# One transformer layer on one core: another fixed order of the stages on every engine

### What does this kernel compute?

```python
q = split_heads(x @ Wq.T + bq); k = ...; v = ...          # of layernorm(x)
q, k = rope(q), rope(k)
att = softmax(where(tril, q @ k.T / sqrt(8), -inf)) @ v
x = x + _layernorm(att @ Wo.T + bo)
logits = x @ gate_W.T + gate_b; top1 = argmax(logits)      # of layernorm(x)
inter = relu(x @ wi_W.T + wi_b + (x @ lora_A[top1].T) @ lora_B[top1].T)
x = x + _layernorm(inter @ wo_W.T + wo_b)
```

### Which lines change?

All four strings of `ORDER` are replaced by others with the same letters in the same numbers. What TensorE waits for before it writes `bench[0]` or `bench[1]` was written out by hand for the old order; now a small table, `emptied`, keeps for each bank the semaphore that says that its last content has been read, and the next stage in the order that takes the bank waits for that. V waits in addition, at the first round of a piece, for the piece's values. The diff has all four strings; of the bookkeeping it shows the parts of F, T and the first stages of E, and the other stages of E change in the same way.

```diff
--- before.py
+++ after.py
@@ -106,23 +106,23 @@
 
 ORDER = {
     "PE":
-        "01001WW1WWWWTTTTWWWBSSSSVSSVSTSTVTVTBSSFSFSVSSFVSSVSSVSTSTVSTSTSVFSBSSVSVSFSSVSVSSVFSVSESVSSVSTS"
-        "VSTESVSSTVSETSVSSBSSVSVESSVSESVSFSSVESVSSVSESSVSVSESSVFSESSVSVSESSVSVSVSFSVSTVETVTETBSSFESFSSVSF"
-        "SVSVSSVSSTSVSVSSTESVESSVSTSVSSVTSVSSVSFESVESSVESSVEESSVSESVSFSSEVSBSSVSVSFSVSSVESSVSTSVSVSSTVSSV"
-        "STSVSSTESVESSVSVSSEFVESSVESSVEESSVSESVSFSSEVSSVESSVSVSSVSFSVSSBSSVESVESSVSTSVSTSVSSVSTSVESSVESSV"
-        "ESSVESESSVSVSESVSSVSETSSVSVSESVSSVSVSSVSESVESSVSSVESSVSESSVSVSESSVSVSESBSSESVSVSESVSVSESVSSEVSSV"
-        "SVSSVSSEVESSVSSVESSVESSVESSVESSVSESVSSEVSSVSESVSESVSSVSSVSSVESSVESSVSSVESSVESSVESSVESSVSESSVSVV",
+        "00011FWTTTWWTBWSFWWWWFSS1WSSVSTTSSVTTBSSVFSSVFSSSFVVSSVSTTSVSTTSSVVSFESBSSVSFSVSESFESSVVVSSVSTVS"
+        "SETSSVSETSSVSSVVSETSVSSBSSVVSSFESSVVSSESSVTSSVVSSVSEESSVSTESSVVSSVSETSESSVSVSVSSTVSSBESSVVSSEFSV"
+        "SVSSEFVSSESSVVSSESSVVSSEESVSSTSVSVSSETSVSSVESVSSTSVSETSSVVSSVFSVSSBSSVSEFSVSESVSSVFESSVVSSESSVVS"
+        "SVTSSESVSSEETSSVSVSSVSESVSTESSVESVSSVSTSVSSVSESVSFESVSSVVSSVEFSSBSSVVSSESSVVSSESSVVSSEESVSSVSSFE"
+        "SVSESVSSVSVSSTESVSSVSSVSVSVSSTESVSTESSVVSSTVSSEVSSESSVVSSESVSSEESVSSVVSSBSSEVSESVSESVSSVSVSSVSSV"
+        "SESVSESSVSVSVSSEVSSESSVVSSESSVVSSEESSVSESVSVSSEVSESVSSVSSVSSVSESSVESSVVSSVESSESSVVSSESVSSEESVVV",
     "DVE":
-        "NN010N01G01GF1NGGGGTGBGGGGVGTVTBFFGGFFGGGVGTTFBVFGGGGGGFEVLTEFETEBEVEEEFEEEVFGGGGGGFETFETVETETBF"
-        "EFGGGGFETFETEEGTGVTEFEEEEEEFGBGGGVFEFEETGTGTETEEEEFVEEEEEFGEGGEGEFBEEVEGTGTETEEEEEEETVEEEEEEEEEB"
-        "EEVEEEEEEEEEEEEEVEEEEEEEEEEEEEV",
+        "N010N0GG10FGGFGTG1GGBFGG1FGTGTGFGBFNFVVGGFFGTGTGGFBEGGFEVFEFEVEGETGEEVTGLEBFEGGGNTEGVEGTEEEVTEET"
+        "EBEEEFEGGEGGEFFEVTEETEGTGTEEFBEEVFEEGEFGVGGEETEGTEEETEEETEFFEEGVFGEBVEEGGEEEGFEGGEETEETTVEETEEEE"
+        "BEEEEEEEEEVEEEEEEEEEEEEEEEEEVVE",
     "ACT":
-        "GGGTTTXXGGXXXGXXTXTXXXXXXGGXXXGXXTXXTXXXXXXXXXXGGXXGXXXXXXTXXXXTXXXXXXXXXXXXXXXXXXXXXXXXXXXXXXGX"
-        "XXXXXXXXXXXXXXXXXXXXXXXGXXXXXXXXXXXXXXXXXXXXXXXXXXXXXXXXXXXGXXXXXXXXXXXXXXXXXXXXXXXXXXXXXXXXXXXX"
-        "XXXGXXXXXXXXXXXXXXXXXXXXXXXXXXXXXXXXXXXXXXXXXXXXXXXXXXXXXXXXXXXXXXXXXXXXXXXXXXXXXXXXXXXXXXXXXXXX"
+        "GGGTTTGXGXXXGXXTTXXXXXGXXGXXGXXXTXXTXXXXGXXXXXXGGXXXXXTXXXXXXXTXXXXXXXXXXXXGXXXXXXXXXXXXXXXXXXXX"
+        "XXXXXXXXXXXXXXXXXXXXGXXXXXXXXXXXXXXXXXXXXXXXXXXXXXXXXXXXXXXXXXXXXXGXXXXXXXXXXXXXXXXXXXXXXXXXXXXX"
+        "XXXXXXXXXXGXXXXXXXXXXXXXXXXXXXXXXXXXXXXXXXXXXXXXXXXXXXXXXXXXXXXXXXXXXXXXXXXXXXXXXXXXXXXXXXXXXXXX"
         "XXXXXXXXXXXXXXXXXXXXXXXXX",
     "POOL":
-        "NNNMMMMMMMMMMMMMMMMMMMMMMEMMEMMMMMMMMEEMMEMMMMEMMEMMEMMEMMEEMMMMEMMEEMMMMEEEMMMMEEEMMEMM",
+        "NMMMMMMMMMNMMMMMMMMMEEMMMMMMMMMMEMMNEEMMMMMMEMMEEMMMMEMMEEMMMMEMMEMMEMMEMMEEMMMMEEEMMMME",
 }
 
 
@@ -251,9 +251,12 @@
 
         block = ctx.enter_context(nc.Block())
 
+        def bench_of(i, k):
+            return 1 - k % 2 if i < SPLIT else 0
+
         def turned_at(i, k):
 
-            return (score_banks[k] if i == 0 else bench[1 - k % 2 if i < SPLIT else 0][:, :]).bitcast(BF16)
+            return (score_banks[k] if i == 0 else bench[bench_of(i, k)][:, :]).bitcast(BF16)
 
         def turned_to(i, k):
             tile = 2 * i + k // 2
@@ -380,15 +383,25 @@
                                bias=wib_s[:, f:f + 1]).then_inc(ta.sem, 1)
 
 
+
+        emptied = {}
+
+        def take(b):
+
+            if b in emptied:
+                nc.tensor.wait_ge(*emptied[b])
+            return bench[b]
+
+        def take_again(b, own):
+
+            return bench[b] if emptied[b] == own else take(b)
+
         def f_pe(i):
             pe, fd_, fp_, turn = nc.tensor, fd[i % 2], fp[i % 2], i // 2
-            m, xn, xnT = bench[1 if i == 1 else 0], xn_[:, i % 2, :, :], xnT_[:, i % 2, :]
-
-
-            if i == 2:
-                pe.wait_ge(fd[0].sem, fd[0].at(0, "v"))
-            if i > 1:
-                wait_rows(pe, i - 1, 3)
+            b, xn, xnT = 1 if i == 1 else 0, xn_[:, i % 2, :, :], xnT_[:, i % 2, :]
+
+            m = take(b)
+            emptied[b] = (fd_.sem, fd_.at(turn, "xnT"))
             pe.wait_ge(fd_.sem, fd_.at(turn, "xb"))
             for t in range(2):
                 mm = pe.transpose(m[:, t * P:(t + 1) * P], xn[:, t, :], ident[:, :])
@@ -397,12 +410,16 @@
             if i == 0:
                 pe.wait_ge(w_in, 4 * 16)
             pe.wait_ge(fd_.sem, fd_.at(turn, "xnT"))
+            m = take_again(b, (fd_.sem, fd_.at(turn, "xnT")))
+            emptied[b] = (fd_.sem, fd_.at(turn, "qkb"))
             for t in range(2):
                 mm = pe.matmul(m[:, 2 * D * t:2 * D * (t + 1)], xnT[:, t * P:(t + 1) * P], wqkv_s[:, 0:2 * D],
                                start=True, stop=True)
             mm.then_inc(fp_.sem, 1)
             yield
             pe.wait_ge(fd_.sem, fd_.at(turn, "qkb"))
+            m = take_again(b, (fd_.sem, fd_.at(turn, "qkb")))
+            emptied[b] = (fd_.sem, fd_.at(turn, "v"))
             for t in range(2):
                 mm = pe.matmul(m[:, t * P:(t + 1) * P], xnT[:, t * P:(t + 1) * P], wqkv_s[:, 2 * D:3 * D],
                                start=True, stop=True)
@@ -412,16 +429,10 @@
         def t_pe(i):
             pe = nc.tensor
             for k in range(NTS):
-                if 0 < i < SPLIT and k >= 2:
-                    wait_rows(pe, i, k - 2)
-                elif i >= SPLIT and k:
-                    wait_rows(pe, i, k - 1)
-                elif i == 1:
-                    pe.wait_ge(fd[1 - k].sem, fd[1 - k].at(0, "v"))
-                elif i:
-                    if i == 2 and k == 0:
-                        wait_rows(pe, 1, 2)
-                    pe.wait_ge(fd[i % 2].sem, fd[i % 2].at(i // 2, "v"))
+                if i:
+                    b = bench_of(i, k)
+                    take(b)
+                    emptied[b] = (out_act if by_scalar(i, k) else out_dve, rows_by(by_scalar(i, k), i, k))
                 if k == 0:
                     pe.wait_ge(gd.sem, gd.at(i, "s"))
                     wait_copy(pe, i, "q2")
@@ -434,15 +445,20 @@
                 yield
 
         def e_pe(j):
-            pe, m = nc.tensor, bench[1]
-            cols = 2 * j * P
-
+            pe, cols = nc.tensor, 2 * j * P
+
+            def turn(*, after, out):
+
+                own = (ed.sem, ed.at(j, after))
+                pe.wait_ge(*own)
+                m = take_again(1, own)
+                emptied[1] = (ed.sem, ed.at(j, out))
+                return m
 
             if j == 0:
                 pe.wait_ge(w2_in, 8 * 16)
-                wait_rows(pe, SPLIT - 1, 2)
-            else:
-                pe.wait_ge(ed.sem, ed.at(j - 1, "fb"))
+            m = take(1)
+            emptied[1] = (ed.sem, ed.at(j, "y"))
...
@@ -639,6 +654,8 @@
                     pe.wait_ge(probs_ready, 2 * r.n + 2)
                     if r.last:
                         pe.wait_ge(masked, MASKED[r.n])
+                    if r.opens:
+                        pe.wait_ge(fd[r.p % 2].sem, fd[r.p % 2].at(r.p // 2, "v"))
                     if r.begins and r.p:
                         pe.wait_ge(mixed_out, 2 * (r.p - 1) + r.bank + 1)
                     for j in range(2):
```

More of the change, by code:

```diff
@@ L452, in e_pe @@
             yield
-            pe.wait_ge(ed.sem, ed.at(j, "y"))
+            m = turn(after="y", out="yT")
             for t in range(2):
@@ L457, in e_pe @@
             yield
-            pe.wait_ge(ed.sem, ed.at(j, "yT"))
+            m = turn(after="yT", out="ab")
             for t in range(2):
@@ L462, in e_pe @@
             yield
-            pe.wait_ge(ed.sem, ed.at(j, "hb"))
+            m = turn(after="hb", out="hT")
             for t in range(2):
@@ L467, in e_pe @@
             yield
-            pe.wait_ge(ed.sem, ed.at(j, "hT"))
+            m = turn(after="hT", out="lg")
             for t in range(2):
@@ L472, in e_pe @@
             yield
-            pe.wait_ge(ed.sem, ed.at(j, "u3"))
+            m = turn(after="u3", out="umT")
             for k in range(2):
@@ L479, in e_pe @@
             yield
-            pe.wait_ge(ed.sem, ed.at(j, "umT"))
             if j == 0:
@@ L483, in e_pe @@
             for f in range(FC):
+                if f % 2 == 0:
+                    m = turn(after=("umT", "h1")[f // 2], out=("h1", "h3")[f // 2])
                 hidden, half_bank = slice(f * P, (f + 1) * P), m[:, 2 * P * (f % 2):2 * P * (f % 2 + 1)]
-                if f == 2:
-                    pe.wait_ge(ed.sem, ed.at(j, "h1"))
                 pe.matmul(half_bank, wi_s[:, hidden], hT[:, :], start=True, stop=False)
@@ L492, in e_pe @@
                     yield
-            pe.wait_ge(ed.sem, ed.at(j, "h3"))
+            m = turn(after="h3", out="fb")
             for t in range(2):
```

### Where does the old version spend its time?

The page is one execution under the profiler, slowest core; times in us unless marked ns, Lnnn a source line. Parts: engine busy times, 40 slices in busy tenths (PEclk is TensorE's granted clock), DMA queues, the critical chain, the costliest instruction groups (busy, mean ns, idle before and its releaser), DMA issues.

```text
span 386.0 us, 10380 instructions
## 1 busy us (share of the span) xinstructions
PE 344.9 (89%) x4309; PEld 177.5 (46%) x4309; DVE 221.3 (57%) x780; ACT 286.0 (74%) x329; POOL 68.4 (18%) x115
## 2 busy tenths in 40 slices
PE   4856779798999699999999989999999999999883
PEld 3532434344454454464445534554454445345453
DVE  3797394796439777738763677334413442532463
ACT  1057598899979189959996899789888977996400
POOL 6213132113111202111201220102102201010210
PEclk9996889999999989999999999999999999999998
DMA  6100000000000000000000000000000000000000
GB/s 213 47 2 0 3 2 4 2 2 3 2 2 3 15 3 2 4 0 17 3 3 2 15 3 2 2 16 3 2 3 17 2 2 0 16 2 2 16 0 15
DMA packets 4262, 4.30 MB, mean 11 GB/s; under 512 B 784, under 2 KB 3216, under 8 KB 4208
## 3 DMA queue, kind: packets, MB, share of 16 engines
q1 hardware_dynamic: 4208, 3.55, 3.0%
HBM read 2.50 MB, written 1.05 MB: 9 GB/s over the span
## 4 chain that ended last, share of the span: by engine, by line
PE 66%; ACT 12%; issue 10%; DVE 7%; POOL 3%; DMA 1%; SPq 1%; POOLq 0%; ACTq 0%; DVEq 0%
PE mixed L647 28%; PE scores L631 18%; ACT probs L369 10%; PE bench L487 4%; PE bench L496 4%; PE bench L431 3%; PE bench L401 3%; POOL probs L722 2%; PE bench L489 2%; DMA xs<-x 1%; PE bench L470 1%; PE bench L407 1%; PE bench L460 1%; ACT parts L346 1%; PE bench L394 1%
## 5 line engine op out<-in xcount | busy, mean ns | idle before, releaser
L369 ACT ACTIVATE probs<-scores 128x1024 f32<-128x1024 f32 (+1 forms) x288 | 263.4, 978 | 53.9 <-PE scores L631 51.2
L647 PE MATMUL mixed<-probs,va 128*18 128x256 f32 (+1 forms) x2304 | 148.2, 376 | 3.7 <-POOL probs L722 3.6
L631 PE MATMUL scores<-qa,ka 64*128 64x256 bf16 (+1 forms) x1152 | 100.3, 271 | 18.8 <-ACT probs L369 10.9
L647 PEld LDWEIGHTS mixed<-probs,va 128*18 128x18 f32 x2304 | 54.4, 98 | 61.1 <-issue 29.8
L631 PEld LDWEIGHTS scores<-qa,ka 64*128 64x128 bf16 x1152 | 36.7, 94 | 85.9 <-ACT probs L369 55.0
L722 POOL TENSOR_SCALAR_AFFINE_SELECT probs<-probs 128x512 f32<-128x512 f32 x64 | 42.0, 674 | 183.2 <-ACT probs L369 182.9
L1088 DVE TENSOR_SCALAR hid<-bench,wib_s 128x256 f32<-128x256 f32 x28 | 12.3, 479 | 36.4 <-PE bench L489 36.4
L680 POOL TENSOR_TENSOR rs<-ve,half 128x2 f32<-128x2 f32 x21 | 14.9, 712 | 100.3 <-DVE ve L1032 100.1
L505 PE MATMUL mixed<-rm_rows,ident_b 128*128 128x256 bf16 x92 | 15.2, 314 | 5.7 <-POOL future L697 2.4
L431 PE MATMUL bench<-ident_b,parts 128*128 128x128 bf16 x224 | 18.5, 229 | 0.7 <-DVE qa L881 0.5
L487 PE MATMUL bench<-hT,wi_s 128*128 128x256 f32 x56 | 18.1, 405 | 0.0
(11 more groups left out here) (169 smaller groups left out, 330.6 us busy)
## 6 DMA issues: line engine op xcount, KB each, us to landing
xs<-x SPq DMA_DIRECT2D x4, 256.0 KB, 5.1
y<-out_s SPq DMA_DIRECT2D x7, 128.0 KB, 1.8
bias_s<-bias SPq DMA_DIRECT2D x1, 340.0 KB, 4.1
wi_s<-wi SPq DMA_DIRECT2D x1, 256.0 KB, 4.7
wff_s<-wo_ff SPq DMA_DIRECT2D x1, 256.0 KB, 4.0
wqkv_s<-wqkv SPq DMA_DIRECT2D x1, 192.0 KB, 2.8
oa<-lora_b SPq DMA_DIRECT2D x3, 64.0 KB, 4.2
y<-out_s SPq DMA_DIRECT2D x2, 64.0 KB, 1.6
```

Source lines behind the costliest of these rows:

```text
L369: act.activation(probs[n % NB][:, :, 0:used], scores[n % RING][:, :, 0:used], ACT.Exp, scale=SCALE)\
L631: mm = pe.matmul(scores[n % RING][:, bank, col:col + w], ka[lo:lo + HR, pair, kt * P:(kt + 1) * P], qa[lo:lo + HR, pair, q:q + w], start=T ...
L647: mm = pe.matmul(mixed[r.bank][32 * hd:32 * hd + GV, r.q_from[j]:r.q_from[j] + w], va[:, kt, r.g, hd, :], probs[n % NB][:, bank, col:col + w],
```

### What were the times without the change?

| | before |
|---|---|
| median of three runs | 388.9 us (387.2 to 391.99) |
| the profiled execution's own time | 387.83 us |
| its span | 386.0 us |
| TensorE busy | 344.9 us (89%) |
| ScalarE busy | 286.0 us (74%) |
| VectorE busy | 221.3 us (57%) |
| GpSimd busy | 68.4 us (18%) |
| TensorE busy from 60 to 100 us | 35.4 of 40 us |
| TensorE busy from 150 to 350 us | 194.7 of 200 us |
| last values of attention done, tail begins | 363.6 us |

### What happened to the run time?

New time over old: 0.9425, so faster.

The new order took 367.1 us (median of four runs, 365.8 to 370.0) against 390.2 us for the kernel before on the same chip: a ratio of 0.9425, with a 95% interval of 0.934 to 0.951. The kernel is 5.7% faster, and the predicted range of 377 to 389.5 us misses it by 10 us. The profiled execution took 365.8 us, its span is 364.0 us, against a span of 386.0 us before. The profiled execution of the old kernel (387.8 us) was one of its quicker ones, so a saving read between two traces can come out 1 to 3 us smaller than the one between the medians.

The account below looks back on a forecast made before the run. TensorE was taken to set the pace from 60 us, with most winnable idle and low-clock time in the head. Savings of 1, 2, 1 and 2 us off 388.9, less about 1 us, gave 384 us, range 377 to 389.5.

Parts of the forecast that it names:

- TensorE sets the pace behind 60 us: From 60 us on TensorE is nearly always busy, exponentials only wait for it, and an order wins only idle and low-clock time.
- term of 1 us for the shorter VectorE chain ahead of the first scores: Ahead of the first scores: 1 us saved by moving a later chunk's statistics (0.79 us) off that stretch.
- terms of 2 and 1 us for fewer waits and a higher clock from 30 to 60 us: From 30 to 60 us: 2 us from scores and exponentials waiting less, 1 us from a higher clock.
- term of 2 us for 100 to 150 us: From 100 to 150 us: 2 us saved from TensorE's idle time, 3.4 us in the part from 100 to 150.
- sum of 6 us: Whole kernel: the expected savings of 1, 2, 1 and 2 us, taken off 388.9 us.
- about 30 that were counted as open: TensorE's 11.7 us idle and 5 us low-clock cost from 20 to 60 us, about 13 us idle from 60 to 350.
- 1 us off again: Whole kernel: about 1 us of the saving lost where real durations miss those the order was laid out for.
- warm-ups moved behind the first branch: Head: TensorE idle during first scales, first transposes and scores at half clock 10 us more, late partners; ends at 392 us.

### Why was the prediction wrong?

Predicted were 384 us, 5 us less than the 388.9 known then; measured were 367.1 against 390.2 us. The main cause of the measured outcome: in the old order TensorE came to stages whose partner on VectorE, ScalarE or GpSimd had not finished, and its clock fell around such stalls; the new order starts the preparation of a piece much earlier and so has a stage ready more often. By an estimate from the time that each stage of TensorE takes, the old kernel lost 23.8 us in waits at full clock and 10.6 us in stages at the low clock from the first exponential on, the new one 20.0 and 0: 14.4 of the 19.2 us that it saves there. Another 2.6 us lie ahead of the first exponential. How early the preparation starts is seen in the projections to q and k: the third, fourth and fifth piece's start at 26, 42 and 60 us in the new trace, and at 48, 69 and 113 us in the old. That this is the cause was shown at one place: with the old order and the fifth piece's preparation begun about 12 us sooner, and a few stages next to it moved so that all four engines fit, the kernel took 384.7 us instead of 391.0, with as many changes of kind as before. For the head and for the last piece the cause is read from the waits in the traces and was not tried by itself.

Point by point:

- That TensorE sets the pace behind 60 us, and that an order can only win its idle time and its low clock, was mostly right, though TensorE too waited for exponentials there (3.3 us from 100 to 360 us). It left out a third thing. Changes from one kind of matmul to another took 34.3 us of the old kernel. The new order has 407 of them instead of 458. With most of the difference undone (values and scores alternating again at 23 places, 453 changes) the kernel lost 2.3 us, 369.4 against 367.1, with intervals that overlap. The prediction had 0 us for this, without a reason.
- The term of 1 us for the shorter VectorE chain ahead of the first scores measured 2.6 us. Moving the second chunk's statistics alone gave 1.0 us in the trace. The prediction had seen the 0.79 us that statistics take at 19.67 us, and not that VectorE stood at the start until the second chunk of x had landed at 8.2 us. The other 1.6 us stay open.
- The terms of 2 and 1 us for fewer waits and a higher clock from 30 to 60 us measured 5.1 us (from the first piece's first exponential to the third's, 35.9 us before and 30.8 after). With the new order up to the third piece alone the kernel took 380.3 us, 10 us less than before by the medians and 7 us less by the traces.
- The term of 2 us for 100 to 150 us was the one most mis-sized. The fourth piece's stretch, from 93 to 135 us before, fell by 7.4 us and with the stretches around it the gain between the third and the sixth branch was 10 us (380.3 us with the new order up to the third branch only, 370.8 us with it up to the sixth). The prediction counted 3.4 us of idle time there and took a part. The clock (0.97 over the 50 us) and work that can be prepared in the head's idle time come on top: from the fourth piece's first exponential to the fifth's the old order had 32.9 us of work for TensorE and the new one 29.7.
- For the time behind 150 us the prediction had nothing. The new order saved 3 to 4 us there, nearly all of it in the last piece: 65.8 us from its first exponential to the last, instead of 70.0. TensorE is idle for 1.3 us of that stretch instead of 2.5, changes kind 86 times instead of 93, and has one post-attention stage and one value sum fewer to do in it.
- The step that failed is thus the sum of 6 us out of about 30 that were counted as open (11.7 and 5 from 20 to 60 us, 13 behind). It took a fifth of it, with no reason given for that share, and took 1 us off again on the view that a fixed order meets other partners than it was laid out for. Measured were 23 us, of which about 5 by the same estimate (34.3 against 29.6 us) are changes of kind, which were not among the 30. The new order was laid out with durations close enough: behind the third branch it took 280.3 us to the last exponential with its own head and with the old one.
- The prediction feared that warm-ups moved behind the first branch would leave TensorE at half clock in the first transposes and scores and cost 3 us. That did not come true. The new trace has half clock from 10 to 20 us (granted clock 0.51 there, 1.00 in the old trace), but the matmuls of that stretch took no longer: the first projection to q and k took 2.0 us in both traces, the value projection behind it 1.2 us in both, where the third piece's projection to q and k took 1.1 us later at the full clock. With the old head the clock stood low there in some runs too, as from 10.3 to 17.1 us in the run that moved only the second chunk's statistics. So the moved warm-ups need not be its cause.

What stays open is which of the many moves in the head and in the last piece gave how much, and why the clock is low for 7 to 10 us from 32 us on with the old head; the runs exchanged those stretches whole. The two parts, waits and low clock, can't be parted cleanly either: the 10.6 us hold waits of stages that ran partly at the low clock.

### What carries over to other kernels?

Where every engine walks a fixed order, look for the engine that stands at a time when the bound engine has nothing ready, follow the late result back to where its chain starts, and start the chain earlier on all engines at once: here the start moved on three of four engines gave 0, and with GpSimd's root and a few neighbouring stages moved to fit it gave 6 us by the medians, 4 us by the traces. A change of matmul kind has a price (0.1 us here), but pairing stages to save it pays only as far as the buffers between them reach: with three scores in a row and two score buffers it cost 12.8 us. In judging such a change, take the idle time and low clock of the bound engine as what can be won, and do not discount it to a fifth only because each stretch looks nearly full.

### What did the runs show of the hardware?

- The last matmul group of a kind holds TensorE 0.09 us (64-row scores) to 0.11 us (18-column values) longer when another kind follows: V 0.99 against 0.88 us, S 0.32 against 0.23 us, as medians over the two traces (nearly all pairs of V are in the new one). The net cost in a kernel was half of that, 0.05 to 0.06 us, since part of it hides waits.
- Where TensorE stalled several times within some 6 us ahead of the fifth piece, the granted clock fell to half: at 134.2 us in the old kernel, with stalls of 0.5, 0.5 and 1.9 us between 130 and 135 us, and in the runs with stalls of 2.4, 0.9 and 1.0 us or of 0.8, 2.5 and 0.8 us. In the runs without such stalls there it did not fall. How long it stays low does not follow from the stalls alone: behind the old kernel's stalls it was low for 3.4 us, and behind equal ones in the run that paired values in the old order for 6.8 us. The Trainium skill, Perfetto Trace Analysis, Matmul Optimizations, says that the matmul engine scales its power with how much it is used, and that matmuls should therefore run back to back in batches; the traces agree in this place.
- A granted clock of 1.00 in the profile did not always mean matmuls at full speed. In the old kernel's trace it reads 1.00 from 10 to 20 us, and the four matmuls of the first projection to q and k took 2.04 us there, as long as the 2.00 us in the new trace at a granted clock of 0.51; four of the same kind took 1.13 us at 26 us in the new trace.
